# Replicas of the first norm's modulation for tiles 4 to 7 sent directly behind those for tiles 2 and 3; GpSimd clears the second layer's last rows

## The chip, the cores and the metric

The kernel runs on one core of one Trainium2 chip. The metric is the device time of one execution in microseconds, as the median of several runs.

## What is computed

Two transformer layers with conditional modulation, in float32, on `x` of 32 sequences x 32 rows x 144 features and a condition of 32 x 144. Cut to what matters:

```python
def layer(x, c, W):                     # twice, with different attention and activation
    mod = silu(c) @ W.a + W.ba          # (32, 6*144)
    sh1, sc1, g1, sh2, sc2, g2 = split(mod, 6)
    x = x + g1[:, None] * attention(norm(x) * (1 + sc1[:, None]) + sh1[:, None])
    x = x + g2[:, None] * mlp(norm(x) * (1 + sc2[:, None]) + sh2[:, None])
    return x
```

Layer 0 has causal attention over the 32 rows of a sequence with 16 heads of 9 features, and an MLP of 576 with silu. In layer 1 each row attends over its own 16 heads (a 16 x 16 matrix of scores for every row), and the MLP has gelu. So all rows of a sequence share one vector of modulation, and every row is otherwise independent apart from layer 0's attention.

## The kernel before, in words

The 1024 rows are cut into 8 tiles of 128 rows, four sequences each. A tile passes four norms, numbered 0 to 3 (layer 0's attention and MLP, layer 1's attention and MLP). Every operation is a small function of the tile `t` and, for the norms, of the norm `i`; each engine has its own program, a list of such calls that is written out by hand and interleaves the tiles. An engine executes its list strictly in order, and a wait for a semaphore at one call holds up all that stands behind it. The names used below:

- `statistics`, `variance`, `variance_eps` (L744, L748, L752, DVE) make mean and variance; `inverse_root` (L393, GpSimd) makes `rstd`; `centre` (L767, DVE) subtracts the mean and multiplies by the scale; `modulate` (L774, DVE) multiplies by `rstd` and adds the shift, giving `xm`; `transpose_norm` (L1329, PE) transposes it and `copy_norm` (L526, ScalarE) copies it out.
- `values` (L1341) and `queries_keys` (L1357) of layer 0, `spread_keys` (L551, ScalarE), `causal_scores` (L1369, L1374), `causal_max` and `causal_shift` (L795, L799, DVE), `exp_causal` (L559), `transpose_probs` (L1383), `weigh_values` (L1394), `causal_sum_inverse` and `causal_context` (L808, L812, DVE, giving `ctx`), `transpose_context` (L1402), `project0` (L1410), `hidden` (L1426), `mlp_out` (L1438), `gate` and `residual` (L781, L787, DVE). `qkv1` (L1447) and `project1` (L1459) are layer 1's.
- Layer 1's products of heads are elementwise: `score_products` (L275) and `value_products` (L283) run on GpSimd for most of the four groups of heads and on DVE for the others; `sum_scores` (L826) and `sum_values` (L849) on DVE sum them.

**The modulation.** `MOD` holds, for each of the 128 rows and each tile, all 12 vectors. For tiles 0 and 1 the first norm's three vectors are computed in place (`direct`, `copy_direct`, L513). All others go another way: `modulation(i)` on PE and ScalarE makes the vectors of layer i for the 32 sequences (`mods`), `keep(queue, i)` (L289) writes them to HBM (`kept`), and `replicate(queue, q, first, last)` (L297) reads them back for norm q and tiles `first` to `last - 1`, one transfer for each of the four sequence positions in a tile, each spread over 32 partitions. One transfer is 54 KB for one tile, 108 KB for two, 216 KB for four. All of them are issued by SyncE in one list, on one queue, mixed with the loads of the weights. `centre(t, i)` is the first that waits for them.

`rest1` holds the last 16 rows and the bias of layer 1's weights on 32 partitions; all 128 partitions of it are cleared first, by DVE at L877 in the kernel before, and the load of it (L334) waits for that (`zeros1`). `keep_at_work` issues matmuls whose results nobody reads.

Of the kernel before, what the change touches and what calls it, by code (L numbers as in the profile page):

```python
# [15 lines left out]
TILES = NSEQ * SEQ // P  # L16
# [42 lines left out]
    "second": (3,),  # L59
}  # L60
COPIES = {"qT": 2, "Kx": 2, "s0": 2, "p0": 2, "pT": 2, "ctx0": 2, "ctxT": 2, "xm0": TILES, "xm1": 2, "xm3": 2, "xmT0": 2, "xmT2": 2, "xmT3": 2, "hT0": 2, "e1": 2, "mv1": 2, "ve1": 2, "st1": 2, "mv2": 2, "ve2": 2, "st2": 2, "mv3": 2, "ve3": 2, "st3": 2, "st0": TILES, "mv0": TILES, "ve0": TILES, "rstd0": TILES}

# [64 lines left out]
def build(nc, src, out):  # L127
    ctx = ExitStack()
    with ctx:
        def sb(name, shape, dt=F32):  # L130
            return ctx.enter_context(nc.sbuf_tensor(name, shape, dt))

        def copies(name, shape):

            return [sb(f"{name}_{k}", shape) for k in range(COPIES.get(name, 1))]

        def of(held, t):

            return held[t % len(held)]
# [36 lines left out]
        rest1 = sb("rest1", [P, 3 * D + MLP])  # L176
# [20 lines left out]
        qT = copies("qT", [HI + GW, 2, P])  # L197
        Kx = copies("Kx", [HI + GW, 2, SEQS, HG, SEQ])
        Vx = [sb(f"Vx{i}", [P, SEQS, HG, HG, HD + 1]) for i in range(2)]
        mx0 = sb("mx0", [P, 2, 8])  # L200
        s0 = copies("s0", [P, 2, 8, SEQ])
        p0 = copies("p0", [P, 2, 8, SEQ])
        pT = copies("pT", [P, HG, P])
        rs0 = sb("rs0", [P, H])
        ctx0 = copies("ctx0", [P, KC * P])
        ctxT = copies("ctxT", [P, KC, P])
# [4 lines left out]
        e1 = copies("e1", [P, H, H])  # L211
# [19 lines left out]
        S = {}  # L231
# [46 lines left out]
        def head_values(engine, t, hs):  # L278

            n = hs.stop - hs.start  # L280
            p = tile(P1, t % HELD).rearrange("p (h k) -> p h k", k=H)[:, hs, :]
            v = tile(QKV, t % HELD)[:, 2 * D:3 * D].rearrange("p (d h) -> p d h", d=HD)
            return engine.tensor_tensor(pa[:, hs], p.unsqueeze(2).broadcast_to([P, n, HD, H]),  # L283
                                        v.unsqueeze(1).broadcast_to([P, n, HD, H]), ALU.mult)

        def keep(queue, i):

            queue.wait_ge(S[f"act_mod{i}"], 1)
            queue.dma_start(kept[i], mods[i][:]).then_inc(S[f"kept{i}"], 16)  # L289

        def replicate(queue, q, first, last):

            queue.wait_ge(S[f"kept{q // 2}"], 16)
            of = kept[q // 2].rearrange("(h t b) f -> h b t f", h=2, b=SEQS)[q % 2]
            for b in range(SEQS):
                to = MOD[32 * b:32 * b + 32, first:last, 3 * q:3 * q + 3, :].rearrange("r t k f -> r t (k f)")
                queue.dma_start(to, of[b, first:last].unsqueeze(0).broadcast_to([SEQ, last - first, 3 * D])  # L297
                                ).then_inc(modded[q][GROUPS.index(first)], 16)
# [7 lines left out]
        @block.sync  # L306
        def _(sp):
            out_t = out.rearrange("b s f -> (b s) f").rearrange("(t p) f -> p t f", p=P)

            def modulation_weights(i, half):  # L310

                sp.dma_start(wa[i][half][:].rearrange("p k n -> p (k n)"), src[f"wa{i}{half}"]
                             ).then_inc(load[f"wa{i}{half}"], 16)

            sp.dma_start(cnd[:].rearrange("p k b -> p (k b)"), src["cond"]).then_inc(load["cond"], 16)
            modulation_weights(0, 0)
            sp.dma_start(X[:, 0, :], src["x"][:, 0, :]).then_inc(load["x0"], 16)
            sp.dma_start(attn0[:], src["attn0"]).then_inc(load["attn0"], 16)
            sp.wait_ge(S["zeros0"], 1)
            sp.dma_start(rest0[0:REST], src["rest0"]).then_inc(load["rest0"], 16)  # L320
            sp.dma_start(X[:, 1, :], src["x"][:, 1, :]).then_inc(load["x1"], 16)
            modulation_weights(0, 1)
            modulation_weights(1, 0)
            modulation_weights(1, 1)
            sp.dma_start(X[:, 2:TILES, :], src["x"][:, 2:TILES, :]).then_inc(load["x"], 16)
            sp.dma_start(wp0m[:], src["p0"]).then_inc(load["p0"], 16)
            sp.dma_start(w1m[0][:], src["up0"]).then_inc(load["up0"], 16)
            sp.dma_start(w2[0][:].rearrange("p m n -> p (m n)"), src["dn0"]).then_inc(load["dn0"], 16)
            keep(sp, 0)
            replicate(sp, 0, 2, 4)  # L330
            replicate(sp, 1, 1, 2)
            sp.dma_start(wqkvm[:], src["qkv1"]).then_inc(load["qkv1"], 16)
            sp.wait_ge(S["zeros1"], 1)
            sp.dma_start(rest1[0:REST], src["rest1"]).then_inc(load["rest1"], 16)  # L334
            keep(sp, 1)
            replicate(sp, 1, 2, 4)
            replicate(sp, 2, 0, 1)
            replicate(sp, 0, 4, TILES)
            sp.dma_start(wp1[:].rearrange("p j n -> p (j n)"), src["wp1"]).then_inc(load["wp1"], 16)
            replicate(sp, 2, 1, 2)  # L340
            sp.dma_start(w1m[1][:], src["up1"]).then_inc(load["up1"], 16)
            sp.dma_start(w2[1][:].rearrange("p m n -> p (m n)"), src["dn1"]).then_inc(load["dn1"], 16)
            replicate(sp, 3, 0, 1)
            replicate(sp, 2, 2, 4)
            replicate(sp, 1, 4, TILES)
            replicate(sp, 3, 1, 2)
            replicate(sp, 2, 4, TILES)
            replicate(sp, 3, 2, 4)
            replicate(sp, 3, 4, TILES)

            with sp.Fori(0, TILES) as t:
                sp.wait_ge(S["dve_x3"], t + 1)
                sp.dma_start(out_t[:, bass.ds(t, 1), :], X[:, bass.ds(t, 1), :]).then_inc(S["out"], 16)
            sp.wait_ge(S["out"], 16 * TILES)

        @block.gpsimd
        def _(pool):
# [18 lines left out]

            def rest_of_setup():

                for ap in (ctx1, y1):
                    last = nc.gpsimd.memset(ap[:], 0.0)  # L380
                last.then_inc(S["cleared"], 1)
                pool.wait_ge(S["cleared"], 3)
                for ap in (*hT[0], *hT[1]):
                    last = nc.gpsimd.memset(ap[ML:ML + 1, MC - 1, :], 1.0)
                last.then_inc(S["cleared"], 1)
                pool.wait_ge(S["cleared"], 4)
                nc.gpsimd.memset(y1[:, :, D:D + 1], 1.0).then_inc(S["rest_ones"], 1)
                pool.wait_ge(S["rest_ones"], 1)
# [17 lines left out]

            inverse_root(0, 0)
            rest_of_setup()
            inverse_root(1, 0)
            inverse_root(2, 0)  # L410
# [300 lines left out]
        def _(dve):  # L711
# [17 lines left out]
            def clear_values(i):  # L729

                nc.vector.memset(Vx[i][:], 0.0).then_inc(S["zeroed"], 1)
                dve.wait_ge(S["zeroed"], i + 1)
                for h in range(HG):
                    last = nc.vector.memset(Vx[i][32 * h:32 * h + 32, :, :, h, HD:HD + 1], 1.0)
                last.then_inc(S["ones"], 1)
# [53 lines left out]
            def scores(t):  # L789

                return both("sc", t, slice(0, 8 * SEQ)).rearrange("p r (h k) -> p r h k", k=SEQ)
# [5 lines left out]
            def causal_shift(t):  # L797
                dve.wait_ge(S["dve_mx"], t + 1)
                nc.vector.tensor_tensor(of(s0, t)[:], scores(t), mx0[:].unsqueeze(3).broadcast_to([P, 2, 8, SEQ]), ALU.subtract  # L799
                                        ).then_inc(S["dve_s"], 1)  # L800
# [18 lines left out]
            def value_products(t, piece):  # L819
                dve.wait_ge(S["act_p1"], t + 1)  # L820
                head_values(nc.vector, t, slice(piece * HG, (piece + 1) * HG)).then_inc(S[f"pa{piece}"], 1)
# [20 lines left out]
            def heads_sum_inverse(t):  # L842
                dve.wait_ge(S["dve_sum1"], t + 1)
                nc.vector.reciprocal(ri1[:], rs1[:]).then_inc(S["dve_ri1"], 1)

            def sum_values(t, piece):
                hs = slice(piece * HG, (piece + 1) * HG)
                dve.wait_ge(S[f"pa{piece}"], t + 1)
                nc.vector.tensor_reduce(o1[:, hs], pa[:, hs], axis=AX.X, op=ALU.add).then_inc(S[f"o1_{piece}"], 1)  # L849
# [24 lines left out]
            variance(1, 0)  # L874
            variance_eps(1, 0)
            clear_values(1)
            nc.vector.memset(rest1[:], 0.0).then_inc(S["zeros1"], 1)  # L877
            centre(1, 0)
            modulate(1, 0)
            causal_max(0)  # L880
# [215 lines left out]
            heads_sum(3)  # L1096
            modulate(7, 0)
            causal_shift(6)
            sum_values(3, 3)
            value_products(3, 0)  # L1100
            heads_sum_inverse(3)
            sum_values(3, 0)
            sum_values(3, 2)
# [549 lines left out]
```

## Time and profile before

| | us |
|---|---|
| median of 3 runs | 183.83 |
| lowest, highest | 183.53, 184.0 |
| the profiled execution | 182.08 |
| its span, from the first to the last instruction | 180.0 |
| PE busy | 159.1 (88%) |
| DVE busy | 142.5 (79%) |
| GpSimd (POOL) busy | 103.4 (57%) |
| ScalarE (ACT) busy | 99.6 (55%) |
| mean granted clock of TensorE | 0.97 |

Times in the profile are microseconds from the start of the span. PE is TensorE's matmuls, PEld its loads of weights, SPq the issuing of transfers by SyncE. A line of the timeline gives the start and the duration of an instruction, or of several alike that are merged (xcount), then in square brackets how long its engine was idle before it and what released it. The matmuls' ends are modelled. A granted clock of 1.00 is 2.4 GHz, 0.50 is 1.2 GHz. "DMA share" is the busy share of the core's 16 DMA engines.

### The profile page before, as it was taken

The page shows a single profiled execution, that of the slowest core. Times are in us where ns is not written, and L with a number is a line of the kernel's source. Part 1 is how long each engine was busy: PE and PEld are TensorE (multiplying, and loading weights), DVE is VectorE, ACT ScalarE, POOL GpSimd, SP SyncE. Part 2 cuts the span into 40 slices and gives each one's busy share as a digit, 9 for nine tenths or more (in the row PEclk, how much of TensorE's full clock was granted, in tenths as well). Part 3 has the DMA queues.
Part 4 walks back from the last instruction along what each step waited for, and adds up shares of the span by engine and source line. Part 5 has one row for each costly group of instructions (what it writes and reads, how often), then busy time and mean ns, then how long its engine had stood idle before and what let it go on. Part 6 is the DMA issues. An engine that isn't in the chain of part 4 may idle for free.

```text
span 180.0 us, 5484 instructions
## 1 busy us (share of the span) xinstructions
PE 159.1 (88%) x2200; PEld 121.7 (68%) x2205; DVE 142.5 (79%) x409; ACT 99.6 (55%) x207; POOL 103.4 (57%) x176
## 2 busy tenths in 40 slices
PE   7999989539995999999999979998979889996993
PEld 2566648426794678878889748866848756874772
DVE  7655391087484999999998999999999999999611
ACT  3174758117668577688767784935835326451210
POOL 8310150021364484799699789699699598581100
PEclk9999999955899999999999999999999999999999
DMA  5981555999995000000000000000000000000010
GB/s 140 240 278 28 125 148 150 249 313 227 230 226 114 0 4 4 2 4 0 4 18 4 0 4 2 4 0 5 16 0 4 0 16 5 0 0 0 20 49 16
DMA packets 8284, 11.92 MB, mean 66 GB/s; under 512 B 1475, under 2 KB 6979, under 8 KB 8259
## 3 DMA queue, kind: packets, MB, share of 16 engines
q1 hardware_dynamic: 8004, 11.50, 25.7%
q8 instruction: 17, 0.28, 0.7%
q10 hardware_dynamic: 254, 0.07, 0.2%
q14 instruction: 9, 0.07, 0.1%
HBM read 10.76 MB, written 0.81 MB: 64 GB/s over the span
## 4 chain that ended last, share of the span: by engine, by line
PE 54%; DVE 22%; POOL 6%; issue 5%; ACT 5%; SPq 3%; DMA 3%; ACTq 0%; DVEq 0%
PE banks L1426 12%; PE banks L1357 6%; PE banks L1438 6%; DVE bank_d L849 4%; DVE s L826 3%; PE banks L1447 3%; POOL pq L275 3%; SPq L297 3%; PE banks L1459 3%; PE banks L1341 3%; POOL pa L283 3%; DMA MOD<-kept 3%; PE banks L1329 3%; PE banks L1410 2%; DVE pa L283 2%
## 5 line engine op out<-in xcount | busy, mean ns | idle before, releaser
L393 POOL TENSOR_TENSOR rstd<-ve,mhalf 128x1 f32<-128x1 f32 x32 | 18.5, 580 | 55.4 <-DVE ve L752 55.2
L275 POOL TENSOR_TENSOR pq<-QKV 128x288 f32<-128x288 f32 x56 | 43.0, 801 | 6.5 <-ACT QKV L578 6.5
L283 POOL TENSOR_TENSOR pa<-P,QKV 128x288 f32<-128x288 f32 x44 | 37.4, 880 | 3.6 <-ACT P L582 3.3
L1426 PE MATMUL banks<-xmT,w1m 128*128 128x128 f32 (+1 forms) x160 | 32.3, 284 | 1.2 <-ACT xmT L526 1.1
L1426 PE MATMUL banks<-xmT,rest 128*128 128x128 f32 (+1 forms) x160 | 30.9, 275 | 0.0
L1426 PEld LDWEIGHTS banks<-xmT,w1m 128*128 128x128 f32 (+1 forms) x160 | 22.6, 180 | 5.2 <-issue 1.6
L1438 PE MATMUL banks<-w,hT 128*128 128x144 f32 (+1 forms) x160 | 23.0, 292 | 1.0 <-ACT xmT L526 0.4
L1426 PEld LDWEIGHTS banks<-xmT,rest 128*128 128x128 f32 (+1 forms) x160 | 23.4, 181 | 0.0
L826 DVE TENSOR_REDUCE s<-pq 128x64 f32<-128x576 f32 x32 | 23.1, 732 | 0.3 <-POOL pq L275 0.3
L1438 PEld LDWEIGHTS banks<-w,hT 128*128 128x128 f32 (+1 forms) x160 | 20.5, 190 | 4.0 <-ACT hT L589 1.5
L849 DVE TENSOR_REDUCE bank_d<-pa 128x36 f32<-128x576 f32 x32 | 23.0, 739 | 0.0
L526 ACT ACTIVATE xmT<-banks 128x256 f32<-128x256 f32 x32 | 11.8, 383 | 14.6 <-PE banks L1329 14.6
L781 DVE TENSOR_TENSOR banks<-banks,MOD 128x144 f32<-128x144 f32 x32 | 9.7, 306 | 12.4 <-PE banks L1438 7.3
L1329 PE MATMUL banks<-ident,xm 128*128 128x128 f32 x64 | 12.9, 299 | 3.6 <-DVE xm L774 3.6
L1329 PEld LDWEIGHTS banks<-ident,xm 128*128 128x128 f32 x64 | 8.0, 151 | 9.4 <-DVE xm L774 6.3
L551 ACT ACTIVATE Kx<-banks,kmask 100x256 f32<-100x256 f32 x32 | 12.5, 480 | 2.5 <-PE banks L1357 2.5
L1357 PE MATMUL banks<-xmT,attn 128*100 128x128 f32 x64 | 12.7, 280 | 0.0
L1357 PE MATMUL banks<-xmT,rest 128*100 128x128 f32 x64 | 12.2, 273 | 0.0
L588 ACT ACTIVATE hT<-banks 128x512 f32<-128x512 f32 x8 | 4.8, 597 | 13.2 <-PE banks L1426 13.1
L1459 PE MATMUL banks<-wp,y 32*32 32x144 f32 (+1 forms) x320 | 11.4, 283 | 0.4 <-DVE y L865 0.4
L536 ACT ACTIVATE Vx<-banks 32x144 f32<-32x144 f32 x32 | 9.3, 289 | 3.7 <-PE banks L1341 3.4
L767 DVE SCALAR_TENSOR_TENSOR xm<-X,mv,MOD 128x144 f32<-128x144 f32 x8 | 2.9, 366 | 10.5 <-DMA MOD<-kept 8.6
(99 smaller groups left out, 324.4 us busy)
## 6 DMA issues: line engine op xcount, KB each, us to landing
MOD<-kept SPq DMA_DIRECT2D x16, 216.0 KB, 6.2
MOD<-kept SPq DMA_DIRECT2D x16, 108.0 KB, 4.0
wa<-in_wa SPq DMA_DIRECT2D x4, 270.0 KB, 5.4
MOD<-kept SPq DMA_DIRECT2D x20, 54.0 KB, 4.4
w<-in_dn SPq DMA_DIRECT2D x2, 360.0 KB, 6.3
w1m<-in_up SPq DMA_DIRECT2D x2, 288.0 KB, 5.8
out<-X SPq DMA_DIRECT2D x8, 72.0 KB, 1.6
X<-in_x SPq DMA_DIRECT2D x1, 432.0 KB, 7.0
```

The lines of the kernel that those rows point to most:

```text
L275: return engine.tensor_tensor(pq[:, hs], q.unsqueeze(2).broadcast_to([P, n, H, HD]), k.unsqueeze(1).broadcast_to([P, n, H, HD]), ALU.mult)
L283: return engine.tensor_tensor(pa[:, hs], p.unsqueeze(2).broadcast_to([P, n, HD, H]), v.unsqueeze(1).broadcast_to([P, n, HD, H]), ALU.mult)
L393: nc.gpsimd.tensor_tensor(of(rstd[i], t)[:], of(ve[i], t)[:], mhalf[:], ALU.pow).then_inc(S[f"rstd{i}"], 1)
L526: nc.scalar.activation(of(xmT[i], t)[:].rearrange("p k t -> p (k t)"), bank(f"xT{i}", t)[:, 0:KC * P], ACT.Copy).then_inc(S[f"act_xT{i}"], 1)
L551: last = nc.scalar.activation(of(Kx, t)[:, :, :, h, :].rearrange("p j b k -> p (j b) k"), bank("qk", t)[0:HI + GW, 2 * P:4 * P].rearrange( ...
L826: nc.vector.tensor_reduce(s1[:, hs], pq[:, hs], axis=AX.X, op=ALU.add).then_inc(S[f"s1_{piece}"], 1)
L849: nc.vector.tensor_reduce(o1[:, hs], pa[:, hs], axis=AX.X, op=ALU.add).then_inc(S[f"o1_{piece}"], 1)
L1329: last = nc.tensor.transpose(ps[:, k * P:(k + 1) * P], of(xm[i], t)[:, k * P:(k + 1) * P], ident[:])
L1357: last = mm(bank("qk", t)[0:HI + GW, col:col + P], wqk[k][:, which, j, :], of(xmT[0], t)[:, k, :], start=k == 0, stop=k == KC - 1)
L1426: last = mm(dst, w1[i][k][:, m * P:m * P + cols], of(xmT[xi], t)[:, k, :], start=k == 0, stop=k == KC - 1)
L1438: last = mm(dst, of(hT[i], t)[0:r, m, :], w2[i][0:r, m, :], start=m == 0, stop=m == MC - 1)
L1459: last = mm(ps[32 * s:32 * s + 32, 0:D], y2[32 * s:32 * s + rows, j, 0:SEQ], wp1[32 * s:32 * s + rows, j, :], start=j == 0, stop=j == 4)
```

## The change

Four edits:

1. On SyncE, the four transfers of `replicate(sp, 0, 4, TILES)` (the first norm's modulation for tiles 4 to 7, 216 KB each) stand directly behind `replicate(sp, 0, 2, 4)`, where they stood behind `replicate(sp, 2, 0, 1)`.
2. The clearing of `rest1` is GpSimd's, as the first of `rest_of_setup`, where it was DVE's, behind `clear_values(1)`.
3. On DVE, `value_products(3, 0)` stands ahead of `sum_values(3, 3)`, where it stood behind it.
4. `rstd1`, `rstd2` and `rstd3` have two buffers each, where they had one.

```diff
-COPIES = {..., "st1": 2, "mv2": 2, "ve2": 2, "st2": 2, "mv3": 2, "ve3": 2, "st3": 2, "st0": TILES, ...}
+COPIES = {..., "st1": 2, "rstd1": 2, "mv2": 2, "ve2": 2, "st2": 2, "rstd2": 2, "mv3": 2, "ve3": 2, "st3": 2, "rstd3": 2, "st0": TILES, ...}
...
             keep(sp, 0)
             replicate(sp, 0, 2, 4)
+            replicate(sp, 0, 4, TILES)
             replicate(sp, 1, 1, 2)
             sp.dma_start(wqkvm[:], src["qkv1"]).then_inc(load["qkv1"], 16)
             sp.wait_ge(S["zeros1"], 1)
...
             keep(sp, 1)
             replicate(sp, 1, 2, 4)
             replicate(sp, 2, 0, 1)
-            replicate(sp, 0, 4, TILES)
             sp.dma_start(wp1[:].rearrange("p j n -> p (j n)"), src["wp1"]).then_inc(load["wp1"], 16)
             replicate(sp, 2, 1, 2)
...
             def rest_of_setup():
 
+                nc.gpsimd.memset(rest1[:], 0.0).then_inc(S["zeros1"], 1)
                 for ap in (ctx1, y1):
                     last = nc.gpsimd.memset(ap[:], 0.0)
...
             clear_values(1)
-            nc.vector.memset(rest1[:], 0.0).then_inc(S["zeros1"], 1)
             centre(1, 0)
...
             causal_shift(6)
+            value_products(3, 0)
             sum_values(3, 3)
-            value_products(3, 0)
             heads_sum_inverse(3)
```

## Rows read from the trace of the kernel before

**Rows 1.** The page: the span, and its first part.

```profile
span 180.0 us, 5484 instructions
...
PE 159.1 (88%) x2200; PEld 121.7 (68%) x2205; DVE 142.5 (79%) x409; ACT 99.6 (55%) x207; POOL 103.4 (57%) x176
```

**Rows 2.** Waits of DVE, then of PE: us in total, times, longest.

```profile
DVE xm L767 <- DMA MOD<-kept: 8.6, 1, 8.6
...
PE banks L1402 <- DVE ctx L812: 5.1, 1, 5.1
...
PE banks L1341 <- issue: 1.9, 1, 1.9
```

**Rows 3.** The timeline of DVE around its longest wait.

```profile
36.20 0.37 DVE L767 SCALAR_TENSOR_TENSOR xm<-X,mv,MOD 128x144 f32<-128x144 f32 x1 [8.59 <-DMA MOD<-kept]
...
37.99 0.31 DVE L781 TENSOR_TENSOR banks<-banks,MOD 128x144 f32<-128x144 f32 x1
...
39.41 0.38 DVE L767 SCALAR_TENSOR_TENSOR bank_d<-X,mv,MOD 128x144 f32<-128x144 f32 x1
```

**Rows 4.** The timeline of PE, 30 to 62 us.

```profile
30.04 1.39 PE L1438 MATMUL banks<-w,hT 128*128 128x144 f32 x10
...
38.92 0.69 PE L1402 MATMUL banks<-ident,ctx 128*128 128x128 f32 x2 [5.13 <-DVE ctx L812]
...
43.76 1.81 PE L1447 MATMUL banks<-wqkvm,xmT 128*128 128x432 f32 x2
...
48.14 0.39 PE L1426 MATMUL banks<-xmT,w1m 128*128 128x128 f32 x2
...
56.94 0.19 PE L1341 MATMUL banks<-attn,xmT 128*32 128x36 f32 x1 [1.86 <-issue]
...
61.24 0.89 PE L1447 MATMUL banks<-wqkvm,xmT 128*128 128x432 f32 x2
```

**Rows 5.** Busy time by stretch: PE, PEld, DVE, ACT, POOL; then PEclk, DMA share, GB/s.

```profile
31.90:36.20 4.30, 1.88 (x16) 1.67 (x16) 0.00 (x1) 0.41 (x2) 0.00 (x0) 1.00 1.03 245
36.20:46.40 10.20, 7.44 (x50) 4.66 (x51) 7.51 (x27) 4.68 (x10) 1.79 (x3) 0.50 1.07 261
```

**Rows 6.** The timeline of SyncE, 17 to 32 us.

```profile
17.68 4.74 SPq L297 DMA_DIRECT2D MOD<-kept  x8
...
24.77 0.45 SPq L289 DMA_DIRECT2D kept<-mods  x1
25.26 6.57 SPq L297 DMA_DIRECT2D MOD<-kept  x12
```

**Rows 7.** L297, issue to landing: of all issues, then of those from 28.6 to 31.8.

```profile
DMA to landing us min/median/max: 1.9/4.4/9.0
...
DMA to landing us min/median/max: 2.8/3.4/4.8
```

**Rows 8.** The timelines of GpSimd and ScalarE around the pause.

```profile
24.12 2.43 POOL L393 TENSOR_TENSOR rstd<-ve,mhalf 128x1 f32<-128x1 f32 x4 [3.12 <-DVE ve L752]
...
39.92 1.56 ACT L551 ACTIVATE Kx<-banks,kmask 100x256 f32<-100x256 f32 x4
...
47.33 0.53 ACT L578 ACTIVATE QKV<-banks 128x432 f32<-128x432 f32 x1
```

**Rows 9.** The first 14 us: one clearing of GpSimd, then DVE.

```profile
7.38 0.37 POOL L380 MEMSET y<- 128x320 f32 x1
...
7.39 0.37 DVE L767 SCALAR_TENSOR_TENSOR xm<-X,mv,MOD 128x144 f32<-128x144 f32 x1 [0.86 <-ACT MOD L513]
...
12.33 0.37 DVE L767 SCALAR_TENSOR_TENSOR xm<-X,mv,MOD 128x144 f32<-128x144 f32 x1 [1.09 <-ACT MOD L513]
```

**Rows 10.** DVE and GpSimd around the swapped calls.

```profile
104.30 0.99 DVE L774 SCALAR_TENSOR_TENSOR xm<-xm,rstd,MOD 128x144 f32<-128x144 f32 x1
...
105.81 0.74 DVE L849 TENSOR_REDUCE bank_d<-pa 128x36 f32<-128x576 f32 x1
...
101.98 4.71 POOL L283 TENSOR_TENSOR pa<-P,QKV 128x288 f32<-128x288 f32 x6
```

More of the change, by code:

```diff
@@ L60 @@
 }
-COPIES = {"qT": 2, "Kx": 2, "s0": 2, "p0": 2, "pT": 2, "ctx0": 2, "ctxT": 2, "xm0": TILES, "xm1": 2, "xm3": 2, "xmT0": 2, "xmT2": 2, "xmT3": 2, "hT0": 2, "e1": 2, "mv1": 2, "ve1": 2, "st1": 2, "mv2": 2, "ve2": 2, "st2": 2, "mv3": 2, "ve3": 2, "st3": 2, "st0": TILES, "mv0": TILES, "ve0": TILES, "rstd0": TILES}
+COPIES = {"qT": 2, "Kx": 2, "s0": 2, "p0": 2, "pT": 2, "ctx0": 2, "ctxT": 2, "xm0": TILES, "xm1": 2, "xm3": 2, "xmT0": 2, "xmT2": 2, "xmT3": 2, "hT0": 2, "e1": 2, "mv1": 2, "ve1": 2, "st1": 2, "rstd1": 2, "mv2": 2, "ve2": 2, "st2": 2, "rstd2": 2, "mv3": 2, "ve3": 2, "st3": 2, "rstd3": 2, "st0": TILES, "mv0": TILES, "ve0": TILES, "rstd0": TILES}
 def layouts(np, x, cond, w):
```

## The prediction

> **What bounds the kernel now.** I read the page first, then the waits engine by engine, then the timelines of the stretch that they point to. The page shows a span of 180.0 us with PE busy for 88% of it [rows 1]: over most of the run the end moves only if PE's sequence gets shorter or starts earlier. The waits name the exception [rows 2]. DVE has one wait of 8.6 us for a replica of the modulation, and PE has one of 5.1 us for `ctx`, which DVE writes. The timeline of DVE shows that they are one pause [rows 3]: DVE ends `modulate(3, 0)` at 27.61, and the next instruction, `centre(4, 0)`, starts at 36.20, 8.59 later, when the replicas for tiles 4 to 7 have landed. Nothing of tile 4 is urgent there. What hurts is what stands behind it in DVE's order: `gate(0, 1)`, `causal_context(1)`, the third norm of tile 0. PE runs out of work at 33.8, waits 5.13 for `ctx` of tile 1 and goes on at 38.92 [rows 4]. The pause has a second price: from 36.20 to 46.40 the granted clock is 0.50, the 1.2 GHz level, after PE had done nothing from 33.8 on; before it the clock is 1.00, that is 2.4 GHz [rows 5]. The two matmuls of `qkv1(0)` with `wqkvm` show as 1.81 us there, those of `qkv1(1)` as 0.89 [rows 4]. The chain of work that ended last runs over the same places.
>
> Why the replicas are late is on SyncE's timeline [rows 6]. They are the last four of the twelve issues from 25.26 on, so they go out between about 30.0 and 31.83, behind a wait of SP from about 23.4 (two single issues behind the eight that end at 22.42) to 24.77 for the second layer's modulation, although their source (`kept0`) was in HBM by 17.68, when the first replicas went out. From issue to landing the six transfers from 28.6 on took up to 4.8 us [rows 7].
>
> **The move of the four transfers.** They now go directly behind those for tiles 2 and 3. Eight issues from 17.68 took 4.74 us, 0.59 each [rows 6], so the moved four are out at 22.4. With the 4.8 us of [rows 7] from the start of the last one, it lands at 26.7. By volume: 432 KB for tiles 2 and 3 and 864 KB for 4 to 7 are 1.33 MB, which at the 245 GB/s of the saturated stretch [rows 5] take 5.4 us from about 18.5, so 24 plus some latency. DVE asks at 27.61. I take **no wait** there, at either end.
>
> What is late next, step by step:
> - DVE. From `centre(4, 0)` to the end of `centre(6, 0)` takes 1.9 us (36.20 to 38.1), so 27.6 to 29.5; the `rstd` of tiles 3 to 5 that this needs were done at 26.55 [rows 8]. Then `gate(0, 1)` waits for `mlp_out(0, 0)`, which ends at 31.43 [rows 4]. `centre(0, 2)` followed that gate by 1.4 us (38.0 to 39.41), so 32.9 [rows 3].
> - PE. `ctx` of tile 1 is then ready at about 32.3, ahead of PE, which ends `queries_keys(2)` at 33.8. The whole pause of 5.1 us goes, and with it the only idleness that stood ahead of the fall of the clock, so I take 1.00 for the stretch behind it too.
> - ScalarE. Its copy of the context moves behind `copy_queries(2)`; `spread_keys(2)`, 39.92 now, starts at 34.4 and ends at 36.0 (1.56 us, [rows 8]). That, and no longer DVE, releases `causal_scores(2)`, at 36.1.
> - `causal_scores(2)` and `qkv1(0)` at full clock: 1.0 us and 1.6 us in place of 1.6 and 3.0. PE ends them at 38.7. DVE's `causal_shift(2)` ends at 38.8, the exponential at 39.4.
> - So the copy of `QKV` of tile 0 starts at 39.7 where it was 47.33, and `hidden(1, 0)` at 40.1 where it was 48.14 [rows 4, 8]. The shift there is **7.6 us on ScalarE and DVE, 8.0 us on PE**: 5.1 of the pause and 2.5 to 2.9 given back by the clock.
>
> Every engine's order is fixed and everything behind depends on these two, so the shift is carried to the end unless a transfer or the fetching of instructions is not shifted with it.
>
> **What the move pushes back.** Four issues at 0.47 to 0.59 us are 1.9 to 2.4 us. 1.4 of them fall into SP's idle time ahead of 24.77, so the write of `kept1` goes out 0.5 to 1 us later. It now has up to 0.2 MB in front of it; taken as landed at 28.0, the replicas for the third norm of tile 0, (2, 0, 1), go out from 28.0 to 30 or 31 and land at 32.5 to 34 (2.8 to 3.4 us from an issue's start, the least and the median of [rows 7]). `centre(0, 2)` wants them at 32.9: it waits 0 to 1 us. PE wants that tile's transpose only ahead of 36.1, so up to 2 us of waiting is covered. If the cover is gone, it costs what exceeds that. All later issues leave about 2 us earlier than before. Their consumers move by 7.7 us, but they had far more: (2, 1, 2) would land at about 37 and is used at 50, (2, 2, 4) at 43 for use at 65.
>
> **Instructions.** PE waits 1.9 us inside `values(4)` [rows 2], with no releaser in the trace, and goes on at 56.94 [rows 4]. DMA was saturated until then. I take it as a late fetch of instructions, and keep it. The same could hit the first dense group after the removed pause, `values(3)`, which now comes sooner behind its fetch: bounds 0 and 1.9 us, and the wait at 56.94 could also go (0 to 1.9 us of further gain, as DVE waits for the projection behind it). I set 0 for both, for no other group of 64 matmuls shows such a wait.
>
> The Trainium skill ("Runtime: NRT & Kernel Launch", section on instruction fetch mechanics) says that the sequencer fetches the next 16 KiB itself while it executes and that this is mostly hidden. By that rule the wait has another cause and neither term exists; the trace differs from it as far as a wait of 1.9 us stands in the middle of a group.
>
> **The clearing of `rest1`.** DVE loses an operation behind which it stood waiting 1.09 us for ScalarE's `MOD`, until 12.33 [rows 9]; nothing is gained. GpSimd gets it at 7.1. It cleared 320 columns in 0.37 us [rows 9]; 1008 at that rate are 1.2 us. The `rstd` of tile 1, behind it in GpSimd's order, moves from 9.0 to 9.6, while its reader runs at 12.8: nothing lost. The load of `rest1` waits for the clearing, but its issue comes at 24.8.
>
> A rule speaks against this: GpSimd's clearing now stands beside DVE's first `centre` and `modulate`. The trace has both sides. `centre(0, 0)` at 7.39 took 0.37 us beside GpSimd's clearing of `y1`, no more than elsewhere [rows 9]; `modulate(7, 0)`, beside GpSimd's products, took 0.99 [rows 10]. The bounds are 0 and 2 x 0.62 = 1.2 us; I take 0, as the near row has the same pair of operations. The Trainium skill ("GPSIMD Engine Reference", specifications) says that GpSimd shares its SBUF interfaces with VectorE and contends with DVE instructions that have two SBUF inputs, which is what these two are. If all of it held here the time would be 177.3; the row at 7.39 doesn't bear it out, the one of [rows 10] does.
>
> **The swap** of `sum_values(3, 3)` and `value_products(3, 0)`. GpSimd began the products of tile 3 at 101.98, the first pair of which are the sum's input, some 1.6 us of work; DVE took the sum at 105.81 without idling [rows 10]. The two operations take 1.6 us in either order. 0, within 0.7 either way. The second copies of `rstd1` to `rstd3` add no instruction and no wait: 0.
>
> **Sum.** 180.0 - 7.7 = 172.3 us of span. The profiled execution took 182.08 with what lies around the span, the median of the runs shown is 183.83; I take the same shift off it: **176.1 us**.
>
> **The rivals.**
> 1. Something fills part of the gap: a fetch in `values(3)`, (2, 0, 1) landing at 35 and more, or the 1.2 us of DVE beside GpSimd's clearing. Against it, the cover above; for it, a queue that is now full from 19.5 on. A gain of 5.2 to 6.5: about 177.9. Chance 0.17.
> 2. The wait at 56.94 goes as well, as the queue drains some 3 us sooner. A gain of 9.6: 174.3. Chance 0.12.
> 3. The clock falls nevertheless, through a shorter idle time of PE. Only the pause is won: 5.1, then 178.7. Chance 0.05.
> 4. It doesn't do what it says: SyncE's queue serves the transfers so that tiles 4 to 7 land no earlier than 36: 183.8. Landings of up to 9.0 us exist in the full queue [rows 7], but even those give 30.5. Chance 0.02.
> 5. **Slower**: the pause moves to `centre(0, 2)`, whose replicas come behind `kept1`, now behind 864 KB. It ran at 39.41 before [rows 3], so it decides only if they land later than that; landing at 41 would give 185.4. That is 11 us after their issue, beyond the longest of all. Chance 0.02.
>
> **How the numbers follow.** The forecast (7.7 off, with 1 us for the terms set at 0) has 0.62. Eight in ten must reach rival 2 and most of rival 1: 174.0 to 178.3. A difference of 0.3%, 0.55 us, is about what a measurement can tell. Forecast and rivals 1 to 3 are all faster: 0.96; same 0.02, slower 0.02.
>
> **What would show it.** DVE without a wait for `MOD` at 27.6 and PE without one for `ctx`; the clock at 1.00 throughout 30 to 50; `hidden(1, 0)` near 40; DMA full until about 53; `MEMSET rest` on POOL at 7.1 with the first `centre` still at 0.37. I am wrong if DVE waits for `MOD` at `centre(0, 2)` beyond 35, if a 0.50 stands in the clock, or if the shift at `hidden(1, 0)` isn't found at the end.

## The result and the profile after

| | before | changed |
|---|---|---|
| median | 183.92 us (183.53 to 184.59, 4 runs) | 173.05 us (172.58 to 176.66, 4 runs) |
| profiled execution | 182.08 us, span 180.0 | 172.58 us, span 170.6 |

The ratio is 0.9397, with an interval of 0.9358 to 0.9436 (it leaves out executions that took over 1.5% more than the fastest of their kernel, here the one of 176.66). The medians are 10.9 us apart, where 7.7 was forecast, and 173.05 lies below the 174.0 at which the forecast range ended. The two spans are 9.4 us apart.

First the page of the changed kernel, its span, its engines and the granted clock in 40 slices, against [rows 1]:

```profile
span 170.6 us, 5484 instructions
...
PE 155.3 (91%) x2200; PEld 119.6 (70%) x2205; DVE 142.7 (84%) x408; ACT 99.2 (58%) x207; POOL 105.3 (62%) x177
...
PEclk9999999999999999999999999999999999999998
```

No slice has a low clock but the last. PE's 155.3 busy us are 3.8 fewer than before for the same matmuls, as none of them runs at half clock. The waits of DVE and of PE (us in total, times, longest):

```profile
DVE banks L782 <- PE banks L1438: 8.8, 5, 4.0
DVE xm L768 <- ACT MOD L514: 2.9, 2, 2.3
...
PE banks L1329 <- DVE xm L775: 5.0, 6, 1.5
```

The three waits of [rows 2] are all gone: DVE's for the replicas, PE's for `ctx`, and the 1.9 us without a releaser inside `values(4)`. What PE now waits for longest is `xm` from DVE, 1.5 us at once. The timeline of SyncE, against [rows 6], then DVE's around the place of the pause, against [rows 3]:

```profile
17.17 6.74 SPq L297 DMA_DIRECT2D MOD<-kept  x12
...
24.89 0.45 SPq L289 DMA_DIRECT2D kept<-mods  x1
25.39 5.76 SPq L297 DMA_DIRECT2D MOD<-kept  x8
```

```profile
26.99 0.37 DVE L775 SCALAR_TENSOR_TENSOR xm<-xm,rstd,MOD 128x144 f32<-128x144 f32 x1
27.27 0.36 DVE L768 SCALAR_TENSOR_TENSOR xm<-X,mv,MOD 128x144 f32<-128x144 f32 x1
...
31.21 0.32 DVE L782 TENSOR_TENSOR banks<-banks,MOD 128x144 f32<-128x144 f32 x1 [2.06 <-PE banks L1438]
...
32.85 0.38 DVE L768 SCALAR_TENSOR_TENSOR bank_d<-X,mv,MOD 128x144 f32<-128x144 f32 x1
```

`centre(4, 0)` follows `modulate(3, 0)` at once, the next wait is the short one for `mlp_out(0, 0)`, and `centre(0, 2)` starts at 32.85 without waiting for its replicas. PE's timeline, against [rows 4]:

```profile
33.36 0.38 PE L1402 MATMUL banks<-ident,ctx 128*128 128x128 f32 x2
...
36.72 0.99 PE L1447 MATMUL banks<-wqkvm,xmT 128*128 128x432 f32 x2
...
39.78 0.39 PE L1426 MATMUL banks<-xmT,w1m 128*128 128x128 f32 x2
...
46.74 0.51 PE L1410 MATMUL banks<-wp0m,ctxT 128*128 128x144 f32 x2
...
53.83 0.44 PE L1329 MATMUL banks<-ident,xm 128*128 128x128 f32 x2 [1.53 <-DVE xm L775]
...
67.34 0.89 PE L1447 MATMUL banks<-wqkvm,xmT 128*128 128x432 f32 x2
```

The last four of these are `hidden(1, 0)`, which starts at 48.14 in [rows 4]; `project0(2)`, the first behind `values(4)`; the transpose of tile 2's second norm; and `qkv1(2)`. The kernel before has the last three here:

```profile
57.15 0.51 PE L1410 MATMUL banks<-wp0m,ctxT 128*128 128x144 f32 x2
...
62.70 0.44 PE L1329 MATMUL banks<-ident,xm 128*128 128x128 f32 x2
...
76.42 0.89 PE L1447 MATMUL banks<-wqkvm,xmT 128*128 128x432 f32 x2
```

So the lead grows like this: 8.4 us at `hidden(1, 0)` (48.14 to 39.78), 10.4 at `project0(2)` (57.15 to 46.74), back to 8.9 at `transpose_norm(2, 1)` (62.70 to 53.83), 9.1 at `qkv1(2)` (76.42 to 67.34), 9.4 at the end. (The last 0.3 are probably chance: `modulate(7, 0)` took 0.99 us in [rows 10] and 0.36 in this execution, but 0.97 to 1.01 in all the other profiles, and the two further profiles of the changed kernel have spans of 171.0 and 171.1.) The missing wait in `values(4)` brought 2.0 us, and 1.5 of them were lost again by the wait of 1.53 us for DVE, whose two `value_products` of tile 0 now run beside GpSimd's: 1.28 and 1.25 us, where they took 0.74 and 0.72.

This explains 9.4 us of the profiled executions, and leaves 1.5 of the medians' 10.9: before, the profiled execution was 1.8 us faster than the median and faster than all four behind it, after, 0.5 faster.

### The profile page after: what moved, and what is told of

Read it like the earlier page. It is cut to its first block, busy times and chain, and to the rows that moved or that the text cites. A ratio compares the mean times of both kernels' runs of the same rounds, so it can differ in the third digit from the quotient of the medians.

```text
span 170.6 us, 5484 instructions
## 1 busy us (share of the span) xinstructions
PE 155.3 (91%) x2200; PEld 119.6 (70%) x2205; DVE 142.7 (84%) x408; ACT 99.2 (58%) x207; POOL 105.3 (62%) x177
## 4 chain that ended last, share of the span: by engine, by line
PE 41%; DVE 23%; POOL 16%; ACT 15%; issue 4%; ACTq 0%; DVEq 0%
PE banks L1426 10%; POOL pq L275 9%; POOL pa L283 6%; PE banks L1357 6%; PE banks L1438 5%; DVE bank_d L850 4%; DVE s L827 3%; DVE pa L283 3%; ACT L589 2%; PE banks L1283 2%; PE banks L1341 2%; PE banks L1296 2%; PE banks L1447 2%; PE banks L1329 2%; ACT hT L589 2%
## 5 line engine op out<-in xcount | busy, mean ns | idle before, releaser
L283 POOL TENSOR_TENSOR pa<-P,QKV 128x288 f32<-128x288 f32 x44 | 38.5, 906 | 3.4 <-ACT P L583 3.2
L1329 PE MATMUL banks<-ident,xm 128*128 128x128 f32 x64 | 12.3, 286 | 5.0 <-DVE xm L775 5.0
L1329 PEld LDWEIGHTS banks<-ident,xm 128*128 128x128 f32 x64 | 7.2, 140 | 10.7 <-DVE xm L775 8.0
L768 DVE SCALAR_TENSOR_TENSOR bank_d<-X,mv,MOD 128x144 f32<-128x144 f32 x24 | 11.3, 474 | 0.0
```

What stands on the lines that cost most here:

```text
L1329: last = nc.tensor.transpose(ps[:, k * P:(k + 1) * P], of(xm[i], t)[:, k * P:(k + 1) * P], ident[:])
```

## The experiments

Twelve runs, of seven new kernels and of repeats, on three chips, on each beside 11 to 13 executions of the kernel before. Times are medians, and the mean clock of single executions is given beside them, since it goes with part of the spread.

**1. What of the change does it: `move_only` and `move_undone`.**

```diff
 # move_only: the kernel before with
             replicate(sp, 0, 2, 4)
+            replicate(sp, 0, 4, TILES)
...
-            replicate(sp, 0, 4, TILES)
```

> The kernel before with only the four transfers moved. Theory (the move is the whole change): within 0.3 us of the changed kernel, so 173.0 us, span near 170.6, hidden(1, 0) near 39.8 to 40.0, and no PE wait inside values(4). Rival (GpSimd's clearing or the swap carries part of what the forecast missed, 3.1 us): 174 to 176, with a wait of DVE or PE near 12 or near 97 us that the changed kernel doesn't have.

Measured: 175.01 us (173.49 to 178.46, 4 executions at mean clocks of 0.98 to 0.997), span of the profiled one 172.3. Its trace agrees with the changed kernel's up to 56 us (`project0(2)` at 46.74, the wait of 1.53 at 53.82), and then has 3.4 us at half clock:

```profile
55.80:59.20 3.40, 3.40 (x17) 3.17 (x16) 3.16 (x7) 2.41 (x3) 3.40 (x5) 0.50 0.02 5
```

(The columns are busy time of PE, PEld, DVE, ACT, POOL, then clock, DMA share, GB/s.) So the 2 us above the changed kernel's time need not be the other edits, but the run can't tell; hence the repeat in group 4.

`move_undone` is the changed kernel with the four transfers back in their old place.

> The changed kernel with the four transfers put back to their old place; clearing, swap and buffers stay. Theory: equal to the kernel before within 0.3% (183.4 to 184.5), with DVE's wait of 8.6 us and a granted clock of 0.50 for some 10 us. Rival (the other edits bring something, up to 1.2 us either way): 182.7 or 185.1.

Measured: 183.42 us (179.66 to 185.32, 4 executions), beside 183.19 (178.54 to 184.62, 13) of the kernel before: no difference that a spread of 6 us would show. DVE waits 8.7 us for the replicas, PE 5.2 for `ctx`. So no gain of clearing, swap and buffers without the move is seen; group 4 has the closer comparison. Two things in its trace were not expected. There is no wait inside `values(4)` (`project0(2)` starts at 55.95), though the order of the transfers is the one of before. And a second stretch of half clock stands there:

```profile
64.70:68.10 3.40, 3.40 (x18) 3.40 (x17) 3.40 (x7) 2.09 (x3) 3.40 (x6) 0.50 0.02 5
```

Ahead of it PE had waited 1.53 us for DVE in front of `transpose_norm(2, 1)`, which starts at 63.04; `qkv1(2)` starts at 78.06:

```profile
63.04 0.44 PE L1329 MATMUL banks<-ident,xm 128*128 128x128 f32 x2 [1.53 <-DVE xm L775]
...
78.06 0.89 PE L1447 MATMUL banks<-wqkvm,xmT 128*128 128x432 f32 x2
```

15.0 us lie between the two, where at full clock the kernel before needs 13.7 (62.70 to 76.42) and the changed one 13.5 (53.83 to 67.34). So 3.4 us at half clock cost 1.3 to 1.5 us.

**2. The clock's share: `pause_warm`.**

```diff
 # pause_warm: the kernel before with
             queries_keys(2)
+            keep_at_work(psum[0], 22)
             transpose_context(1)
```

> The kernel before with 22 matmuls whose results nobody reads (512 columns, some 0.22 us each, 4.8 us) in PE's pause ahead of transpose_context(1): the pause stays, its idleness goes. Theory (the clock's fall costs 2.5 to 2.9 us): clock 1.00 throughout, hidden(1, 0) near 45.5, span 177.3 if the wait inside values(4) stays, time 2.5 to 3 us below the kernel before. Rival (the half clock lies beside DVE's and ScalarE's work and costs under 1 us): span 179 or more, though the clock is 1.00. If a late fetch behind a full queue makes the wait in values(4), it stays here or grows to 3 to 4 us, since PE comes there sooner while the queue is as full as before.

Measured: 180.85 us (179.34 to 185.35, 10 executions), 2.3 below the 183.19 of the kernel before on the same chip; the interval of the ratio (0.9933 to 1.0085) doesn't separate them, as the kernel before had two executions of 178.54 and 179.02 there, at a clock of 0.99. Seven of the ten have a clock of 0.996 or 1.00 and take 179.34 to 180.94, three have 0.981 and take 184.9 to 185.4. The price of the clock is therefore read from the profile alone. The windows of the place that had the half clock in [rows 5], and PE's timeline:

```profile
31.90:38.00 6.10, 6.10 (x67) 3.92 (x65) 0.00 (x0) 0.81 (x3) 0.00 (x0) 1.00 0.98 242
38.00:46.40 8.40, 5.72 (x57) 3.06 (x55) 7.28 (x27) 3.94 (x9) 1.79 (x3) 1.00 0.91 254
```

```profile
41.13 0.44 PE L1402 MATMUL banks<-ident,ctx 128*128 128x128 f32 x2 [2.19 <-DVE ctx L812]
...
47.70 0.39 PE L1426 MATMUL banks<-xmT,w1m 128*128 128x128 f32 x2
...
54.66 0.51 PE L1410 MATMUL banks<-wp0m,ctxT 128*128 128x144 f32 x2
```

DVE waited 10.4 us for the replicas in this execution, 1.8 more than before, so the pause ended later; from there to `hidden(1, 0)` it takes 6.6 us (41.13 to 47.70) against 9.2 before (38.92 to 48.14). The clock's fall cost **2.6 us**, inside the 2.5 to 2.9 of the theory. The last expectation missed: PE came to `values(4)` sooner behind the pause, with the queue as full, and had no wait there. Group 3 shows why.

**3. What makes PE's wait without a releaser: `tail_held` and `more_traffic`.**

```diff
 # tail_held: the kernel before with
             replicate(sp, 1, 4, TILES)
+            sp.wait_ge(S["dve_x1"], 3)
             replicate(sp, 3, 1, 2)
```

> The kernel before with the last 16 transfers of the modulation held back until residual(2, 1), near 70 us, so that the queue runs empty near 46. Theory (the wait of 1.9 us inside values(4) is a fetch of instructions behind a full queue): the pause and the half clock stay, hidden(1, 0) stays at 48.1, the wait in values(4) is gone, project0(2) starts at 55.3 in place of 57.15, span 178.2 and time about 1.9 us lower, unless held transfers are then late. Rival (the wait belongs to PE's own order, whatever the queue holds): wait still 1.9 us, span 180.

Measured: 183.02 us (182.17 to 183.64), span 180.1, no faster. The queue is empty where it should be, and the wait in `values(4)` is gone: `project0(2)` starts at 54.55, 2.6 us earlier than before, partly because the first half clock was shorter in this execution (6.8 us for 10.2). But a wait of 0.86 us stands in `hidden(1, 0)`, and a second stretch of half clock (63.2 to 66.6 us) and a wait of 1.52 us for DVE took back the rest. The windows, then PE:

```profile
46.00:50.00 4.00, 3.13 (x40) 2.76 (x26) 3.37 (x5) 3.51 (x8) 3.33 (x4) 1.00 0.04 10
```

```profile
48.38 0.27 PE L1427 MATMUL banks<-xmT,rest 128*128 128x128 f32 x1 [0.86 <-issue]
```

Right on the wait, wrong on the time; and since `move_undone` lost the wait without any such edit, this run alone proves little. The run in the other direction does more:

```diff
 # more_traffic: the changed kernel with
             sp.dma_start(w2[1][:]...)
+            for i, half in ((0, 0), (0, 1), (1, 0), (1, 1)):
+                sp.dma_start(wa[i][half][:]..., src[f"wa{i}{half}"]).then_inc(load["again"], 16)
             replicate(sp, 3, 0, 1)
```

> The changed kernel with the four weights of the modulation, 1.08 MB, loaded once more behind dn1 (nobody waits for them): SyncE's queue is full over 36 to 48 us, where in the changed kernel its share is about 0.75. Theory (PE's fetches of 16 KB wait behind a full queue): the packet that the changed kernel has at 40.1 comes at 43 or later, and PE waits 1 us or more, with no releaser in the trace, in hidden(1, 0) or values(4). Rival (the wait went with the pause, whatever the queue holds): no such wait, span within 0.5 us of 170.6.

Measured: 177.11 us (175.36 to 179.01, 4 executions), ratio to the kernel before 0.9645 (0.9543 to 0.9747), 4 us above the changed kernel (`changed_again`, same chip). Two waits without a releaser, on PE's timeline, then the window behind the second:

```profile
42.19 0.27 PE L1428 MATMUL banks<-xmT,rest 128*128 128x128 f32 x1 [1.71 <-issue]
...
50.58 0.20 PE L1343 MATMUL banks<-attn,xmT 128*32 128x36 f32 x1 [2.23 <-issue]
```

```profile
52.50:55.90 3.40, 3.40 (x31) 3.19 (x16) 3.40 (x10) 0.42 (x2) 1.49 (x3) 0.50 1.07 231
```

The two waits are 3.9 us together, as the spans are apart (174.9 and 171.0). The 3.4 us at half clock behind them cost about what the wait of 1.53 us for DVE did, which this execution doesn't have.

And the DMA queues in 47.6 to 49.0 us of it, then in 40.0 to 42.5 us of the changed kernel, which have the same packet of PE's instructions (q8, an instruction queue of the profile, with 17 packets of 16 KB in all, for the 4405 matmuls and loads of weights on its page):

```profile
q1 hardware_dynamic: 250, 0.33, 102.8%
q8 instruction: 1, 0.02, 5.5%
```

```profile
q1 hardware_dynamic: 366, 0.55, 86.0%
q8 instruction: 1, 0.02, 5.7%
```

It is the fifth of the 17, and starts at 47.65 and 40.12. Between 40.7 and 47.6 us `more_traffic` has no packet of q8, with q1 at 106% of the engines' time; the kernel before has none between 46.4 and 53.8 us, with q1 at 107%, and its fifth starts at 53.85, just ahead of its wait. The other profiles bear it out. Each of the seven waits of PE without a releaser that are longer than 0.4 us, those of group 4's profiles included, ends 2.7 to 3.1 us behind the start of a packet of q8:

| profile | packet starts | wait ends | apart |
|---|---|---|---|
| before | 53.85 | 56.94 | 3.1 |
| `before_look_a` | 57.46 | 60.15 | 2.7 |
| `before_look_b` | 48.49 | 51.35 | 2.9 |
| `before_look_b` | 57.31 | 60.02 | 2.7 |
| `tail_held` | 45.49 | 48.38 | 2.9 |
| `more_traffic` | 39.31 | 42.19 | 2.9 |
| `more_traffic` | 47.65 | 50.58 | 2.9 |

In `move_undone` and `pause_warm`, with a queue as full, the fifth packet starts at 52.64 and 50.81, and `project0(2)`, which stands right behind `values(4)`, starts 3.3 and 3.9 us later: PE came there when its instructions had arrived. So a full data queue makes the packet late, and whether PE stands still depends on how far it is by then, which differs from execution to execution. The theory holds in this form, and its rival falls.

**4. What the executions behind the median may have: two more profiles of the kernel before, and the changed kernel and `move_only` side by side.** `changed_again`, `changed_third` and `move_only_again` repeat kernels that were described.

> The kernel before, profiled once more, to find what its executions of 183 to 185 us have that the profiled one of 182.08 (span 180.0) had not. Theory (a second fall of the granted clock some 60 us into the run, behind the wait of 1.53 us in front of transpose_norm(2, 1)): wherever the span is 181.5 or more, the trace has a second stretch at 0.50 beside the one that follows the pause, and it costs 1.3 to 1.7 us. Rival (more or longer waits of PE for its instructions): one stretch at 0.50 only, and PE waits of over 1 us with no releaser at more than one place.

Measured: 187.93 us, span 186.0, mean clock 0.95.

> The same as before_look_a, a second look: theory and rival as there. If both looks have spans within 0.3 us of 180.0, they tell nothing and the question stays open.

Measured: 186.37 us, span 184.4, mean clock 0.981. PE's waits without a releaser in `before_look_b`, then the windows of 61.5 to 68.5 us in `before_look_a` and in `before_look_b`:

```profile
PE banks L1341 <- issue: 2.5, 1, 2.5
PE banks L1426 <- issue: 1.7, 1, 1.7
```

```profile
61.50:68.50 7.00, 6.74 (x55) 5.44 (x54) 7.00 (x16) 2.40 (x8) 2.96 (x4) 0.51 0.01 2
```

```profile
61.50:68.50 7.00, 6.65 (x83) 5.11 (x90) 6.33 (x16) 3.44 (x10) 2.52 (x4) 0.76 0.00 0
```

Neither theory nor rival holds as it was put. Both profiles have a second stretch of half clock between 61 and 69 us, as `move_undone` and `tail_held` have, but it doesn't follow a wait of 1.53 us for DVE, which neither has: it follows PE's wait in `values(4)`, of 1.37 us in `before_look_a` and 2.51 in `before_look_b`. Late instructions at two places, 4.2 us in all against 1.9 in the kernel before's first profile, are in `before_look_b` alone, whose first half clock lasts 3.4 us where it was 10.2. And both started 2.4 us late (the transposes of `xm` that stand at 25.34 in the kernel before stand at 27.8); the loads of `wa` landed as fast as before (3.2 to 6.7 us for 3.3 to 6.5), and the cause isn't shown. These 2.4 us are the largest single piece of the 4.4 us that `before_look_b` is longer than the first profile, and a good third of the 6.0 us of `before_look_a`.

The waits in `values(4)` and in front of `transpose_norm(2, 1)` exclude each other. In the four profiles with the former (before, these two, `more_traffic`) DVE's two products take 0.74 and 0.72 us and the latter is missing; in the others they take 1.27 to 1.28 and 1.25 to 1.26 us, and the latter is there, except where group 5 changes the place.

With these two the kernel before spreads over 178.83 to 187.93 us on that chip, at mean clocks of 0.95 to 0.99, that is with some 3 to 19 us at half clock (twice what the mean lacks from 1.00, times the span).

> The changed kernel itself, so that the next three are compared with it on one chip, and to see how often its clock falls for a while. Theory (the half clock that the kernel before has beside the large fall is a second, shorter one some 60 us into the run, which costs about 1.7 us each time): executions with a mean clock of 1.00 take 172.5 to 173.2 us, those at 0.99 or 0.98 are 1.3 to 4 us longer, and the kernel before stays at 0.96 to 0.99. Rival: the executions spread by as much at one and the same clock.

Measured: 173.0 us (172.55 to 173.63, 6 executions; mean clock 1.00 in five, 0.996 in one), ratio 0.9466 (0.9413 to 0.9518). The kernel before beside it: 183.28 us (181.76 to 187.95), clocks 0.954 to 0.981. At a clock of 0.972 alone it takes 182.0, 181.9, 182.3, 184.1 or 184.9, so the clock isn't all of its spread: the rival has its part.

> The kernel before with only the four transfers moved, beside the changed kernel on one chip, since its first executions had a mean clock of 0.98 to 0.997 and a median of 175.0. Theory (the clearing on GpSimd, the swap and the second buffers bring nothing; the difference was how often the clock fell): median within 0.5 us of the changed kernel's, and equal times at equal clocks. Rival (they bring up to 2 us): median 1 to 2 us above the changed kernel's, at equal clocks too.

> The changed kernel beside move_only_again. Theory: 172.5 to 173.2 where the clock is 1.00; its median within 0.5 us of that of move_only_again. Rival: 1 to 2 us below it.

Measured: 173.86 (173.09 to 175.62, 6 executions) and 173.05 (172.87 to 178.6), beside 182.8 (178.83 to 185.95, 11) of the kernel before. At a clock of 1.00 they have the same span, 171.0 and 171.3 against 171.0 to 171.2. `move_only` is at 0.997 or 1.00 in three executions of six and at 0.98 to 0.988 in three, the changed kernel at 0.997 or 1.00 in five of six. So the move is the gain, to 0.3 us at full clock; that the other edits make falls of the clock rarer, which would be up to the 0.8 us between the medians, isn't excluded by so few executions.

**5. The wait of 1.53 us that remains: `wait_filled` and `norm_first`.** `wait_filled` puts `keep_at_work(psum[0], 6)` ahead of `transpose_norm(2, 1)`.

> The changed kernel with 6 matmuls whose results nobody reads ahead of transpose_norm(2, 1), where PE waits 1.53 us for DVE (6 x 0.22 = 1.3 us): the wait stays, PE's idleness in it goes. Theory (this wait lets the clock fall in some executions): span 170.6 as before where the clock was 1.00, but no execution below 0.99, and the median equals the lowest within 0.5 us. Rival (the falls come from elsewhere): executions at 0.98 and 0.99 as often as in the changed kernel.

Measured: 173.07 us (172.68 to 173.44, 6 executions, all at 0.996 or 1.00): no execution below 0.99, as the theory wants, but `changed_again` had none either, and of all 16 executions of the changed kernel only one is below it (178.6 us at 0.981, beside 176.66 at 0.990), so it separates nothing.

```diff
 # norm_first: the changed kernel, DVE
             value_products(0, 0)
             variance(2, 1)
-            value_products(0, 1)
             variance_eps(2, 1)
-            sum_values(0, 0)
+            value_products(0, 1)
             centre(2, 1)
-            causal_max(3)
             modulate(2, 1)
+            causal_max(3)
             causal_shift(3)
+            sum_values(0, 0)
```

> The changed kernel with variance_eps, centre and modulate of tile 2's second norm ahead of sum_values(0, 0) and causal_max(3) on DVE, and the former two parts ahead of value_products(0, 1) as far as they can be. Theory (PE's 1.53 us in front of transpose_norm(2, 1) are a wait for DVE's order, which took the place of the wait in values(4)): transpose_norm(2, 1) starts at 52.3 in place of 53.83, and 0.5 to 1.5 us of it reach the end: 171.6 to 172.5. Rival (the time is taken back by the third tile's softmax, released later on DVE): 173.0, with PE waiting in front of transpose_probs(3).

Measured: 173.13 us (172.44 to 175.34), as the changed kernel's 173.0. The wait is gone, but the lead shrinks at once:

```profile
51.99 0.44 PE L1329 MATMUL banks<-ident,xm 128*128 128x128 f32 x2
...
66.88 0.89 PE L1447 MATMUL banks<-wqkvm,xmT 128*128 128x432 f32 x2
```

1.8 us earlier at the transpose, 0.5 at `qkv1(2)`, 0 at the end. The rival was right in substance: PE waited for ScalarE three times instead, 0.28 us in front of `causal_scores(3)`, 0.30 of `transpose_probs(3)` and 0.71 of `transpose_context(3)`. No experiment points to a version that beats the changed kernel.

## Why the prediction was wrong

The direction was right, and the move did what the forecast said by the way that it said; the size was 3.1 us short (10.9 for 7.7). Of these, 1.7 stand between the spans (9.4 for 7.7) and about 1.5 between the profiled executions and the medians. By its own steps:

- **The move.** No wait at `centre(4, 0)`: right. SP's issues, the write of `kept1` (forecast 0.5 to 1 us later, measured 24.77 to 24.89) and `centre(0, 2)` at 32.9 (measured 32.85): right, with no wait there at all.
- **The shift at `hidden(1, 0)`.** 40.1 was forecast and 39.78 measured, 0.26 of it because this execution ran 0.26 us ahead from the start (the transposes of 25.34 stand at 25.08). 8.0 us on PE forecast, 8.1 measured without that; the sum took 7.7, 0.4 less than that. The clock's part, 2.5 to 2.9, was 2.6 by `pause_warm`.
- **Transfers pushed back, the clearing, the swap:** 0 each; `centre(0, 2)` has no wait, and at full clock `move_only_again` and `changed_third` have the same spans to 0.3 us. GpSimd's clearing took 0.94 us (I had 1.2), and `centre(0, 0)` beside it 0.37, as these rows of the changed kernel's timeline show; the rule of the Trainium skill that I had weighed against the change ("GPSIMD Engine Reference", specifications) cost nothing at this place.

```profile
7.13 0.94 POOL L379 MEMSET rest<- 128x1008 f32 x1
...
7.14 0.37 DVE L768 SCALAR_TENSOR_TENSOR xm<-X,mv,MOD 128x144 f32<-128x144 f32 x1 [0.59 <-ACT MOD L514]
```

- **The wait in `values(4)`, kept, with the term for its going set at 0: this term was mis-sized.** The reason given, that no other group of 64 matmuls shows such a wait, tells nothing of whether this one stays. It went in every profile of the changed kernel, which the text had as rival 2 with a chance of 0.12. It brought 2.0 us on the spot and, behind the wait for DVE that took its place, about 0.5. Rival 2's reason was not the right one: its queue was to drain 3 us sooner, but it drains near 56 us in both kernels. PE is 8.4 us earlier at `values(4)` (46.04 for 54.40), and its fifth packet of instructions comes 13.7 us earlier (40.12 for 53.85), at a time when the queue takes 0.86 of the engines' time and not 1.07. And its price of 9.6 us lies near the measured 9.4 in part by luck, as 1.5 us were lost again, and 0.26 of the head start and the 0.3 of `modulate(7, 0)` came on top. The Trainium skill ("Runtime: NRT & Kernel Launch", instruction fetch mechanics) says that such fetches are mostly hidden; `more_traffic` shows when they aren't: with the queue full, 3.9 us in two waits.
- **"I take the same shift off the median": this step failed, and it is the largest single term, about 1.5 of the 3.1 us.** It took the shift of one trace, of an execution faster than all behind the median (182.08 against 183.53 and more), for that of the others. The gap between the profiled execution and the median was 1.8 us before and 0.5 after. What the executions behind the first median had is open, as no trace of them exists. The traces of `move_undone`, `tail_held` and of the two more profiles show three costs that vary: a second stretch of half clock (1.3 to 1.5 us for 3.4 us of it), late instructions (0 to 4.2 us), and a start that is 2.4 us late. The first two are rare in the changed kernel: its three profiles have neither, and 14 of its 16 executions lie within 172.55 to 173.63. The other two took 176.66 and 178.6. That the late start has to do with the change isn't shown.

The page had shown a hint that I read past: [rows 5]'s clock and [rows 2]'s wait have the pause and the full queue as their ground, so that removing the pause could remove more in other executions than in the profiled one. The difference of 1.8 us between the profiled execution of before and its median should have been a term of its own, and rival 2 worth more than 0.12, at a price of some 0.5 us.

## What to carry to other kernels

When a pause is removed, count three things: the pause, the half clock behind it, and the costs that vary from execution to execution; the last can't be read from one profile, so compare its time with the median first. A transfer that waits at the end of a queue for another layer's data, though its own source is long there, is worth finding on SyncE's timeline. And keep the data queue short of full where PE runs through many short matmuls, for its instructions come over the same 16 DMA engines.

## What the runs showed of the hardware

- PE can stand still for 0.86 to 2.5 us in the middle of a group of matmuls with no releaser in the trace. Each of seven such waits ended 2.7 to 3.1 us behind the start of a 16 KB packet of instructions, and 1.08 MB of additional transfers made PE wait so at two places (1.71 and 2.23 us).
- DVE's products of 128 x 576 took 1.28 us beside GpSimd's, 0.74 alone; `modulate(7, 0)` beside GpSimd's products took 0.97 to 1.01 us in thirteen profiles and 0.36 in one, the changed kernel's first.
- A wait of PE of 1.53 us was followed by 3.4 us at half clock in one profile and by none in another of the same kernel (`move_only`, `move_only_again`). Waits of 1.37 and 2.51 us in `values(4)` were followed by 6.8 and 3.4 us, one of 1.86 by none.
